# A third x2 buffer, a second power buffer and another order of work in a fused attention and feed-forward kernel

### What does this kernel compute?

```python
x = x + cross_attention(layernorm(x), ctx_1024, mask, Wq, bq, Wk, bk, Wv, bv, Wo, bo)   # softmax over 77 keys
h = layernorm(x)
real = einsum('bti,io->bto', h, cos(theta + theta_noise))
imag = einsum('bti,io->bto', h, sin(phi + phi_noise))
x = x + sqrt(real * real + imag * imag)
```

### What does the change do?

x2 gets a third buffer and power a second one, in memory that the start of the kernel has used. On ScalarE the four normalised tiles of the later x stand together ahead of the roots, which come after the squares of tile 1. On VectorE the logits come before the third low half, the first sum of squares before the later x's low halves, and the final sum after the second sum of squares. SyncE sends the first transpose of the next group ahead of the store.

```diff
+        third_x2 = angle_w[1][:, :].rearrange("p (t d) -> p t d", t=TILES)
+        second_power = angle_w[0][:, :].rearrange("p (t d) -> p t d", t=TILES)
+        x2_of = [(x2[0][:, :, :], x2[1][:, :, :], third_x2)[m % 3] for m in range(GROUPS)]
+        power_of = [(power[:, :, :], second_power)[n % 2] for n in range(GROUPS)]
...
+                if n < LAST:
+                    transpose_h(n + 1, [0])
                 sp.wait_ge(result_made, n)
                 sp.dma_start(out[(n - 1) % BATCH, (n - 1) // BATCH], result[:, :, :]).then_inc(stored, 16)
                 if n < LAST:
-                    transpose_h(n + 1, [0, 1])
+                    transpose_h(n + 1, [1])
...
                 square(n, 0, 0)
                 square(n, 0, 1)
                 if more:
-                    high_of_x(n + 2, 0)
+                    for j in range(TILES):
+                        high_of_x(n + 2, j)
+                square(n, 1, 0)
+                square(n, 1, 1)
                 roots(n - 1)
-                if more:
-                    high_of_x(n + 2, 1)
-                square(n, 1, 0)
-                if more:
-                    high_of_x(n + 2, 2)
-                    high_of_x(n + 2, 3)
-                square(n, 1, 1)
+                high_half(n + 1, 1 - b, 0)
                 square(n, 2, 0)
-                high_half(n + 1, 1 - b, 0)
+                high_half(n + 1, 1 - b, 1)
                 square(n, 2, 1)
-                high_half(n + 1, 1 - b, 1)
+                high_half(n + 1, 1 - b, 2)
                 square(n, 3, 0)
-                high_half(n + 1, 1 - b, 2)
...
-                if not isinstance(m, int) or m > 1:
-                    dve.wait_ge(result_made, m - 1)
+                if m > 2:
+                    dve.wait_ge(result_made, m - 2)
...
-                if not isinstance(n, int) or n > 0:
-                    dve.wait_ge(result_made, n)
+                if n > 1:
+                    dve.wait_ge(result_made, n - 1)
...
                     softmax_shift(m, a)
+                    low_half(n, 2)
                     if more:
                         stats_of_later_x(n + 2)
                     low_probs(m)
...
+                add_squares(n, 0)
                 if more:
                     low_of_x(n + 2, 0)
-                finish(n - 1, a)
-                if more:
                     low_of_x(n + 2, 1)
                 residual(m, a, 0)
+                stats_of_x2(m, a, 0)
+                stats_ready(m, 0)
                 if more:
                     low_of_x(n + 2, 2)
-                stats_of_x2(m, a, 0)
-                stats_ready(m, 0)
-                add_squares(n, 0)
                 mean_of_x2(m, 0)
                 if more:
                     low_of_x(n + 2, 3)
...
                 add_squares(n, 1)
                 mean_of_x2(m, 1)
+                finish(n - 1, a)
                 low_half(m, 0)
                 residual(m, a, 2)
                 stats_of_x2(m, a, 2)
                 stats_ready(m, 2)
-                add_squares(n, 2)
+                low_half(m, 1)
                 mean_of_x2(m, 2)
-                low_half(m, 1)
                 residual(m, a, 3)
                 stats_of_x2(m, a, 3)
                 stats_ready(m, 3)
-                low_half(m, 2)
+                add_squares(n, 2)
                 mean_of_x2(m, 3)
 
             for n in range(1, LAST):
                 step(n, n % BATCH)
+            low_half(LAST, 2)
             add_squares(LAST - 1, 3)
```

More of the change, by code:

```diff
@@ L851, in high_half @@
                 act.wait_ge(shift2_made, TILES * m + j - TILES + 1)
-                nc.scalar.activation(h[j % 2][:, :], x2[b][:, j, :], ACT.Identity,
+                nc.scalar.activation(h[j % 2][:, :], x2_of[m][:, j, :], ACT.Identity,
                                      bias=shift2[:, j:j + 1], scale=rstd2[:, j:j + 1]).then_inc(h_made, 1)
@@ L900, in roots @@
                 act.wait_ge(power_made, TILES * (n + 1))
-                nc.scalar.activation(power[:, :, :], power[:, :, :], ACT.Sqrt).then_inc(root_made, 1)
+                nc.scalar.activation(power_of[n], power_of[n], ACT.Sqrt).then_inc(root_made, 1)
             def values_turned(c):
@@ L997, in _ @@
                 act.wait_ge(power_made, TILES * LAST + j + 1)
-                nc.scalar.activation(power[:, j, :], power[:, j, :], ACT.Sqrt).then_inc(root_made, 1)
+                nc.scalar.activation(power_of[LAST][:, j, :], power_of[LAST][:, j, :], ACT.Sqrt).then_inc(root_made, 1)
             for half in range(2):
@@ L1003, in _ @@
                 cols_ = slice(HALF_DIM * half, HALF_DIM * half + HALF_DIM)
-                nc.scalar.activation(power[:, TILES - 1, cols_], power[:, TILES - 1, cols_], ACT.Sqrt).then_inc(root_made, 1)
+                nc.scalar.activation(power_of[LAST][:, TILES - 1, cols_], power_of[LAST][:, TILES - 1, cols_], ACT.Sqrt).then_inc(root_made, 1)
         @block.vector
@@ L1160, in residual @@
                 dve.wait_ge(inv_total_made, m + 1)
-                if not isinstance(m, int) or m > 1:
-                    dve.wait_ge(result_made, m - 1)
-                nc.vector.scalar_tensor_tensor(out=x2[b][:, j, :], in0=att_bank[j % 2][:, :], scalar=inv_total[:, j:j + 1],
+                if m > 2:
+                    dve.wait_ge(result_made, m - 2)
+                nc.vector.scalar_tensor_tensor(out=x2_of[m][:, j, :], in0=att_bank[j % 2][:, :], scalar=inv_total[:, j:j + 1],
                                                in1=x_of[m][:, j, :], op0=ALU.mult, op1=ALU.add).then_inc(x2_made, 1)
@@ L1168, in stats_of_x2 @@
                 dve.wait_ge(x2_made, TILES * m + j + 1)
-                nc.vector.bn_stats(stats2[:, j, :], x2[b][:, j, :]).then_inc(stats2_made, 1)
+                nc.vector.bn_stats(stats2[:, j, :], x2_of[m][:, j, :]).then_inc(stats2_made, 1)
             def stats_ready(m, j):
@@ L1205, in add_squares @@
                 dve.wait_ge(im_squared, TILES * n + j + 1)
-                if not isinstance(n, int) or n > 0:
-                    dve.wait_ge(result_made, n)
-                nc.vector.tensor_tensor(power[:, j, :], sq_re[j % 2][:, :], sq_im[j % 2][:, :],
+                if n > 1:
+                    dve.wait_ge(result_made, n - 1)
+                nc.vector.tensor_tensor(power_of[n][:, j, :], sq_re[j % 2][:, :], sq_im[j % 2][:, :],
                                         ALU.add).then_inc(power_made, 1)
@@ L1215, in finish @@
                     dve.wait_ge(stored, 16 * n)
-                nc.vector.tensor_tensor(result[:, :, :], x2[b][:, :, :], power[:, :, :], ALU.add).then_inc(result_made, 1)
+                nc.vector.tensor_tensor(result[:, :, :], x2_of[n], power_of[n], ALU.add).then_inc(result_made, 1)
             dve.wait_ge(v_consts, 4)
@@ L1374, in _ @@
                 dve.wait_ge(stored, 16 * LAST)
-                nc.vector.tensor_tensor(result[:, j, :], x2[1][:, j, :], power[:, j, :], ALU.add).then_inc(result_made, 1)
+                nc.vector.tensor_tensor(result[:, j, :], x2[1][:, j, :], power_of[LAST][:, j, :], ALU.add).then_inc(result_made, 1)
             for half in range(2):
@@ L1379, in _ @@
                 dve.wait_ge(im_squared, TILES * GROUPS + half)
-                nc.vector.tensor_tensor(power[:, TILES - 1, cols_], sq_re[1][:, cols_], sq_im[1][:, cols_],
+                nc.vector.tensor_tensor(power_of[LAST][:, TILES - 1, cols_], sq_re[1][:, cols_], sq_im[1][:, cols_],
                                         ALU.add).then_inc(power_made, 1)
@@ L1383, in _ @@
                 nc.vector.tensor_tensor(result[:, TILES - 1, cols_], x2[1][:, TILES - 1, cols_],
-                                        power[:, TILES - 1, cols_], ALU.add).then_inc(result_made, 1)
+                                        power_of[LAST][:, TILES - 1, cols_], ALU.add).then_inc(result_made, 1)
 def kernel(x, ctx_1024, mask_BxS2_bk0, L0_xattn_Wq, L0_xattn_bq, L0_xattn_Wk, L0_xattn_bk, L0_xattn_Wv, L0_xattn_bv,
```

### Where does the old version spend its time?

One profiled execution on the slowest core, in us unless ns is written; L12 is line 12 of the kernel. 1 busy time (PEld: TensorE's weight loads), 2 busy tenths in 40 slices (PEclk: granted clock), 3 DMA queues, 4 the chain that ended last, 5 costly groups with the idle time before them and its releaser, 6 DMA issues.

```text
span 258.5 us, 4029 instructions
## 1 busy us (share of the span) xinstructions
PE 234.2 (91%) x1262; PEld 123.0 (48%) x1262; DVE 184.1 (71%) x364; ACT 173.8 (67%) x295; POOL 61.0 (24%) x168
## 2 busy tenths in 40 slices
PE   6999899999999596998999879989798799998993
PEld 2898336465544153444444444434343344434462
DVE  1775899968875697849793987489766973684543
ACT  2303769942784966897679767996699659464643
POOL 1001365113443033302331231304230330033000
PEclk9999999999999979999999999999999999999998
DMA  6999979890593299647956489539542953444342
GB/s 206 377 425 374 396 174 159 240 253 8 101 355 72 41 240 208 165 81 107 268 198 122 81 251 237 98 71 258 102 81 42 245 130 74 123 121 83 118 170 81
DMA packets 69936, 44.82 MB, mean 173 GB/s; under 512 B 63671, under 2 KB 63927, under 8 KB 67486
## 3 DMA queue, kind: packets, MB, share of 16 engines
q1 hardware_dynamic: 68965, 43.37, 63.4%
q0 software_dynamic: 288, 1.05, 2.4%
q10 hardware_dynamic: 664, 0.18, 0.3%
HBM read 20.42 MB, written 8.39 MB: 111 GB/s over the span
## 4 chain that ended last, share of the span: by engine, by line
DVE 25%; PE 19%; ACT 18%; issue 11%; DMA 10%; POOL 9%; SPq 7%; POOLq 0%; DVEq 0%; ACTq 0%
DVE wv L1216 5%; DMA angle_w<-in_phi 5%; DVE stats L1077 5%; ACT wk L901 4%; ACT h L852 4%; SPq L278 3%; DVE x L1163 3%; DVE stats L1169 3%; ACT L901 3%; ACT h_split L856 3%; PE re L563 3%; DMA hT<-h_split 3%; PE re L565 3%; PE re L564 3%; DMA angle_w<-in_phi_noise 2%
## 5 line engine op out<-in xcount | busy, mean ns | idle before, releaser
L563 PE MATMUL re<-w_hi,hT 128*128 128x512 f16 x100 | 38.0, 380 | 7.2 <-DMA hT<-h_split 7.1
L852 ACT ACTIVATE h<-x,shift,rstd 128x512 f32<-128x512 f32 x28 | 22.7, 812 | 28.3 <-POOL shift L436 28.3
L563 PE MATMUL im<-w_hi,hT 128*128 128x512 f16 x100 | 37.9, 379 | 0.0
L565 PE MATMUL re<-w_hi,hT 128*128 128x512 f16 x100 | 37.9, 379 | 0.0
L565 PE MATMUL im<-w_hi,hT 128*128 128x512 f16 x100 | 37.9, 379 | 0.0
L564 PE MATMUL re<-w_lo,hT 128*128 128x512 f16 x100 | 37.9, 379 | 0.0
L564 PE MATMUL im<-w_lo,hT 128*128 128x512 f16 x100 | 37.9, 379 | 0.0
L429 POOL TENSOR_TENSOR veps<-mv,eps 128x1 f32<-128x1 f32 x28 | 10.0, 357 | 115.6 <-DVE mv L1176 115.6
L1194 DVE SCALAR_TENSOR_TENSOR h_split<-h,h_split 128x512 f16<-128x512 f32 x32 | 21.9, 684 | 15.2 <-ACT h_split L856 14.5
L1216 DVE TENSOR_TENSOR wv<-x,wk 128x2048 f32<-128x2048 f32 x7 | 16.0, 2292 | 17.2 <-ACT wk L901 17.2
L1169 DVE BATCH_NORM_STATS2 stats<-x 128x6 f32<-128x512 f32 x32 | 22.1, 691 | 0.8
(11 more groups left out here) (214 smaller groups left out, 519.9 us busy)
## 6 DMA issues: line engine op xcount, KB each, us to landing
out_rows<-wv SPq DMA_DIRECT2D x7, 1024.0 KB, 4.6
xb<-in_x SPq DMA_DIRECT2D x5, 1024.0 KB, 7.5
xTb<-in_xT SPq DMA_DIRECT2D x3, 1024.0 KB, 9.6
wqT<-in_x SPq DMA_DIRECT2D x2, 1024.0 KB, 5.1
wk<-in_Wk SPq DMA_DIRECT2D x2, 512.0 KB, 5.4
wqT<-in_WqT SPq DMA_DIRECT2D x4, 256.0 KB, 7.5
wv<-in_Wv SPq DMA_DIRECT2D x1, 1024.0 KB, 13.5
wo<-in_Wo SPq DMA_DIRECT2D x1, 1024.0 KB, 16.4
```

Source lines behind the costliest of these rows:

```text
L563: nc.tensor.matmul(bank_[:, :], hT[j][:, 0, k, :], w_hi[part][:, k, :], start=(k == 0), stop=False)
L565: last = nc.tensor.matmul(bank_[:, :], hT[j][:, 1, k, :], w_hi[part][:, k, :], start=False, stop=(k == CH - 1))
L852: nc.scalar.activation(h[j % 2][:, :], x2[b][:, j, :], ACT.Identity, bias=shift2[:, j:j + 1], scale=rstd2[:, j:j + 1]).then_inc(h_made, 1)
```

### What were the times without the change?

| | |
|---|---|
| time, median of 3 runs | 260.45 us (259.8 to 262.03) |
| the profiled execution's own time | 260.3 us |
| its span | 258.5 us |
| busy: PE / DVE / ACT / POOL | 234.2 (91%) / 184.1 (71%) / 173.8 (67%) / 61.0 us (24%) |
| mean granted TensorE clock | 0.991 |
| residual (L1163), one | 742 ns |
| statistics of x2 (L1169), one | 691 ns |
| square of a product (L886), one | 583 ns |
| store of a group, issue to landing | 4.6 us |

### What happened to the run time?

New time over old: 0.951, so faster.

The changed kernel takes 247.78 us as a median of four runs (247.0 to 248.83), the kernel before 260.52 us: a ratio of 0.951 with a 95% interval of 0.945 to 0.957.

What follows compares the result with a forecast made beforehand. No engine was held full; a ring through three set a 27.4 us turn. Counted terms of 25.1 us, with gaps 25.5 to 26.5, took 4.5 to 9.5 us off over about five turns: 254 us, 8 in 10 between 249 and 260.

Steps and rivals of the forecast that it cites:

- a ring through three of them: Logits to logits across three engines, none full: one turn lasting 27.4 us was claimed to set the step.
- the mechanism: With three x2 buffers, two of four residuals and their normalisations run while ScalarE is on the four later tiles.
- the size of a turn: Logits to logits in the changed kernel: counted as 25.1 us, with gaps 25.5 to 26.5, against 27.4 before.
- gaps: Allowance for gaps in the new turn, raising the counted 25.1 us to 25.5 to 26.5.
- the way to the first later tile: From the logits through a later x's statistics to its first normalised tile: 7.0 us of the new turn.
- the four tiles: The later x's normalised tiles on ScalarE, at 1.5 us each: 6.0 us of the new turn.
- the roots: The square roots with their table load: 3.2 us of the new turn.
- the sum: The final sum, which the first residual had to wait for before: 2.3 us of the new turn.
- the rest: VectorE's two low halves, two residuals, two statistics and one addition, 5 us, plus two small means, 0.4 us.
- the bound: TensorE's waits for transposes, 10.0 us in all, taken as about the most that can be won.
- About five turns: How often the saving of 0.9 to 1.9 us counts, for 4.5 to 9.5 us; start and last group hardly change.
- The other side: Late roots and sum delay the first transpose, the store hits the second: about 265 us; 0.11 for slower by over 1%.

### Why was the prediction half as large as the gain?

**The main cause.** A turn of the pipeline, from logits to logits, fell from 27.4 to 24.9 us, in five turns, because the square roots and the final sum no longer stand between the later group's first normalised tile and the first residual. Two more buffers allow this, the order on ScalarE and VectorE uses it, and the first transpose ahead of the store lets TensorE follow. With those parts the kernel took 250.9 us instead of the 260.3 before; the logits ahead of the third low half brought the rest, to 247.8. Without the moved transpose the buffers and the order gained 2.5 us instead of 9.4, and the moved transpose alone gained nothing (260.2).

**The limit was named rightly.** The prediction said that no engine is full and that a ring through three of them sets the turn; on the chain of waits these are ScalarE, VectorE and GpSimd. The turn shrank with nearly the same busy work: TensorE's busy time is 234.2 us before and 232.8 after.

**So was the mechanism.** It said that with the sum out of the way two of four residuals run while ScalarE is on the later tiles. VectorE does run two there, the second just after the last later tile, beside two squares, and from the end of the sum to the next logits it is now 5.1 us instead of 13.4. Only their normalisations on ScalarE come later than it said, behind the roots (141.25 and 143.09 in a turn whose last later tile ends at 137.2), beside the sum. With the roots put back behind the first later tile, and the rest of the change kept, the kernel took 261.5 us: without the four tiles ahead of the roots nothing is gained.

**The step that failed is the size of a turn.** The prediction added up 25.1 us and then made it "25.5 to 26.5" for gaps, so that 0.9 to 1.9 us came off each turn; three of the four turns measured 24.7 us, 2.7 less than before, the remaining one 25.4, its way to the first later tile being 0.8 us longer. The largest terms, 16.2 of the 25.1 us (the way to the first later tile, the four tiles, the roots), were counted from start to start on the chain and held their gaps already; the others are durations of single operations, 8.9 us, and took 8.4 with whatever gaps they have. So there was no gap left to add. Term by term, counted against measured in one turn of 24.68 us: to the first later tile 7.0 and 7.6 (the third low half now lies in it), four tiles 6.0 and 5.5, two squares 1.2 and 1.1, the roots 3.2 and 3.2, the sum 2.3 and 2.2, the rest 5.4 and 5.1. These errors come to 0.4 us; the added gaps made it 0.8 to 1.8 us too long. The 25.1 us without them would have given 2.3 us a turn, 11.5 us in five; the measured 2.5 us a turn give 12.5, which is about the gain of 12.7.

**The number of turns was right, the bound was not.** "About five turns" holds: four lie between the five logits with 10.0 us, the fifth ahead of them with 3.0, and the last group changed by 0.3. The prediction also took TensorE's 10.0 us of waits for transposes as about the most that could be won. The spans differ by 13.3: that figure left out TensorE's 2.3 us of waits for residuals in the same stretch, and everything before 100 us, where a single wait for a residual, which ended at 90.15 us, took 3.2 us.

**A part of the change was not in the sum.** The sum ran over ScalarE and VectorE alone and took it for granted that TensorE would get its tiles in time. The moved transpose decides that. In the kernel before, the sum is early, and SyncE sends a store 1.8 to 2.0 us ahead of the transposes (148.86 and 150.88 in one turn), not earlier because the transposes of the later tiles stand ahead of it in its list. In the new order the late sum and the first low half end within 0.6 us of each other, so that with the store first it goes out 0.7 us ahead of the transpose (94.63 and 95.30). With the store put back ahead of the transpose, TensorE got the first tile of a group for which it waited 4.9 to 5.7 us after the issue instead of 3.1, and the kernel took 254.45 us instead of 247.78; most of that stood in the first of the four turns and behind the last logits. The Trainium skill, "DMA: Bandwidth & Descriptors", section "Queues, rings and completion order", says that on each DMA engine the descriptors of one queue "are consumed in ring order". The trace agrees: with the store first, the first packet of the transpose starts at 98.2 us, behind the start of the store's last one at 98.0, and with the transpose first the two change places. The forecast of 254 us is about the time with the store first, but that is luck: the gaps added without need happen to be worth about as much as the delay by the store, which the sum did not hold.

**The other side.** The danger that was named, transposes that collide with the store behind the late sum, for a time of 265 us, is real, but costs 6.7 us only when the store goes ahead of the first transpose; the change had already removed that. In the changed kernel the second transpose does go behind the store, and TensorE, still on the products of the first tile, never waits for it: all of its waits for transposes (three from 95 us on, 3.5 us) are for a group's first tile.

### What carries over to other kernels?

When several engines run fixed lists and none is full, write down the ring from one instruction to itself a turn later; terms taken from start to start already hold their gaps, and what the ring gets shorter by is the gain of each turn. A wait for a buffer inside the ring can be bought off with a buffer, but the buffer is used only where the order of the lists lets work run in that time: ask what can run in the time that the moved step took, and in which place in the list it then stands. When a step is moved later, look at what it triggers at its new time: here a 1 MB store came to lie right in front of the transpose on which the next group waits, and the moved transpose, worth nothing by itself, was worth 6.7 us in the new order.

### What did the hardware show that was not expected?

TensorE's clock did not answer to the length of its wait alone. After a wait of 2.34 us in the changed kernel it fell to 0.67 (mean of 100 to 102 us), and the first products started 0.43 us apart instead of 0.215, which cost some 1.6 us over the first eight. After a wait of 2.13 us in the kernel before, and of 2.08 us in the kernel with only the buffers and the new order on ScalarE and VectorE (logits and store as before), it stayed at 1.00; yet in that same kernel a wait of 1.95 us was followed by 0.66 in the next 5 us. What tells these apart was not tried.

A delay of the transposes did not cost the same in every turn. With the store put back ahead of the first transpose, TensorE's first tile came 4.9 us or more after the issue in each group for which it waited, yet three of the four turns were within 0.1 us of the changed kernel's; of the 7.5 us between the two spans 3.6 stood in the first turn and 3.6 behind the last logits. A mean over turns would have hidden that. Why the next turns absorb the delay was not tried.
